# Three edits to a four-layer gated transformer kernel: a semaphore of its own in the third layer's attention, the context attentions written out, and other weights' bookkeeping in the product-key layer

## The chip, the cores and the metric

The kernel runs on one core of one Trainium2 chip. The metric is the device time of one execution, in microseconds (us). Before the change it was 1990.78 us, the median of 3 runs (1990.27 to 1992.15).

## The reference, cut to what matters

Four layers work on x, of 4 sequences of 512 tokens with 128 features, and a context of 4 x 77 tokens. Each layer adds a gated attention and a gated feed-forward part. Everything is float32. The parts that the change touches:

```python
# second and fourth layer: attention of 16 heads of 8 features over the 77 context tokens
attn = softmax(einsum('bhid,bjd->bhij', qh, k) / sqrt(8)); out = einsum('bhij,bjd->bhid', attn, v)
# (the fourth layer adds mask * -9e10 to the scores, and has keys for each head)

# second layer's feed-forward: product keys, 8 heads, 32 x 32 experts, the best 8 by sum of two similarities
sx, ix = top_k(sim[0], 8); sy, iy = top_k(sim[1], 8)
scores, pk = top_k((sx[..., :, None] + sy[..., None, :]).reshape(..., 64), 8)
h = softmax(scores) * gelu_new(einsum('bnd,bnhkd->bnhk', x, down_embed[indices]))
out = einsum('bnhk,bnhkd->bnd', h, up_embed[indices])

# third layer's attention: 16 heads of 64 features over 512 + 77 keys
w = softmax(einsum('bhqd,bhkd->bhqk', q * scale, k * scale)); out = einsum('bhqk,bhkd->bhqd', w, v)
```

## The kernel before

There are eight stages, one after another, each a block in which every engine has its own instruction list in program order. Engines wait for each other by counting semaphores alone; the order of the work is the order in which it is written.

**Attention over the context** (`context_attention`, L882; second and fourth layer). The work is 64 units, each of 128 queries by 4 heads by 77 keys. Eight turns (`TURNS`) have 8 units each. For a unit TensorE makes the scores (L1058), VectorE the negated maxima and the shift (L1146, L1155; with a mask first L1138), ScalarE the exponentials (L1107), TensorE four transposes (L1066), ScalarE the copy out of PSUM (L1113), and for every two units TensorE the sums (L1077). The first and the last turn are written out, and the six between are a hardware loop (`turns`, L1000), in which counts and addresses are computed in registers and each wait is followed by a NOP (`hold`, L54). GpSimd copies the queries of a group of heads into `q_place` (L1038), from which the scores read, and the values into `v_place` (L1040).

**Product keys** (`stage_l1_product_keys`, L1390). Sixteen tiles `t` of 128 tokens. A tile has 8 heads in 4 pairs. The similarities of a tile come from TensorE (`similarity`, L1445) and are copied by ScalarE (`take_scores`, L1502). GpSimd adds the two halves to all 1024 sums of a head, a pair at a time (L1437), into 3 slots. ScalarE takes their exponentials into PSUM (`exponentials`, L1526), where they stand two heads deep. VectorE keeps those at or above the eighth best sum (`choose`, L1579) in 3 slots of a pair. The eighth best is found by VectorE: `rank_keys` takes the best 8 of each half, `rank` the pair sums (L1565) and their best 8 (L1569). TensorE multiplies what is chosen with a diagonal matrix of one over the softmax's total (`turn_weights`, L1459); that turns the weights and divides them at once. `mix` (L1590) multiplies by the activated hidden values, and `up` (L1475) is the last product.

The total is that of the 8 best scores: VectorE subtracts the best (L1571), ScalarE takes the exponential (L1511), VectorE adds and inverts (`invert`, L1574), and ScalarE writes the eight diagonals (`diagonals`, L1514). The orders are:

```python
# TensorE, tile t:  turn_weights 0, 1; up(t - 1); turn_weights 2, 3; similarity(t + 2)
# ScalarE, tile t:  exponentials 0; diagonals(t); take_scores(t + 1); exponentials 1, 2, 3; top_exponentials(t + 1)
# VectorE, tile t:  choose 0; mix(t - 1); choose 1; rank_keys(t + 1); choose 2; rank(t + 1); choose 3; invert(t + 1)
```

**Third layer's attention** (`stage_l2_attention`, L1624). 128 iterations, one for 128 queries of two heads (4 batch entries, 8 pairs of heads, 4 query tiles). TensorE makes the scores of the next iteration (L1775), ten transposes of this one's probabilities in pieces X, Y and Z (L1803; in half of the iterations from the second pair of heads on, two more for inverses, L1810), and the sums of the one before (L1826). Piece X is four chunks of the first head, piece Y the first head's last chunk and three of the second, Z the second's last two. VectorE takes the two maxima (L1919), and ScalarE the two exponentials (L1881) into `probs`. The first head's exponential overwrites what X and the first column of Y read; it waits until piece Y is turned, the second head's until Z is.

Of the kernel before, what the change touches and what calls it, by code (L numbers as in the profile page):

```python
# [11 lines left out]
ALU = mybir.AluOpType  # L12
# [869 lines left out]
def context_attention(k, name, wq, wk, wv, wo, gate, shared_values, q_bias=None, k_bias=None, v_bias=None, o_bias=None,  # L882
# [17 lines left out]
    with ExitStack() as ctx:  # L900
# [5 lines left out]
        q_place, v_place = sb("q_place", [P, GT, SEQ]), sb("v_place", [CTX, GT, R, 32])  # L906
# [120 lines left out]
        with nc.Block(no_gpsimd_drain=True) as block:  # L1027
            @block.gpsimd
            def _(pool):


                pool.sem_inc(scored, U)
                pool.sem_inc(summed, U // 2)
                with pool.Fori(0, TURNS) as turn:
                    for j in range(GT):

                        hold(pool, scored, turn * U + (j + 1) * NT)
                        nc.gpsimd.tensor_copy(q_place[:, j, :], qT[:, bass.ds(turn * GT // G * SEQ, SEQ)]).then_inc(placed, 1)  # L1038
                        hold(pool, summed, turn * (U // 2) + (j + 1) * (NT // 2))
                        nc.gpsimd.tensor_copy(v_place[:, j, :, 0:D],  # L1040
                                              values[:, bass.ds(turn * GT + j, 1)].rearrange("s o r d -> s (o r) d")).then_inc(placed, 1)

            @block.tensor
            def _(pe):
# [5 lines left out]
                def scores(turn, u):  # L1050
                    j, i = u // NT, u % NT
                    if i == 0:

                        hold(pe, placed, (turn * GT + j) * 2 + 1)
# [14 lines left out]
                def sums(turn, duo):  # L1069
                    j, i = duo // (NT // 2), duo % (NT // 2)  # L1070
                    hold(pe, copied, 2 + turn * U + 2 * duo + 2)
                    if i == 0:

                        hold(pe, placed, (turn * GT + j) * 2 + 2)
# [315 lines left out]
def stage_l1_product_keys(k):  # L1390
# [6 lines left out]
    with ExitStack() as ctx:  # L1397
        def sb(n, shape, dt=F32):
# [6 lines left out]
        neg_max, top_exp = sb("neg_max", [P, 2, H]), sb("top_exp", [P, H, TOP])  # L1405
        total, inv_total = sb("total", [P, H]), sb("inv_total", [P, 2, H])
# [6 lines left out]
        (own, multiplied, sim_ready, shifted, top_ready, inv_ready, diag_ready, sums_ready, exp_ready, chosen_ready, turned,  # L1413
         h_ready, active_ready, mixed_ready, out_ready, added, negated) = [k.sem("l1f_" + n) for n in (
            "own", "multiplied", "sim_ready", "shifted", "top_ready", "inv_ready", "diag_ready", "sums_ready", "exp_ready",
# [12 lines left out]
        with nc.Block(no_gpsimd_drain=True) as block:  # L1428
# [15 lines left out]
            def _(pe):  # L1444
# [56 lines left out]
            def _(act):  # L1501
                def take_scores(t):  # L1502
                    act.wait_ge(multiplied, t + 1)
                    if t >= 2:
                        act.wait_ge(sums_ready, (t - 1) * PAIRS)
                        act.wait_ge(shifted, t - 1)
                    nc.scalar.copy(sim[:, t % 2].rearrange("p g k -> p (g k)"), ps[:, SIM, :]).then_inc(sim_ready, 1)

                def top_exponentials(t):
                    act.wait_ge(shifted, t + 1)  # L1510
                    nc.scalar.activation(top_exp[:], top_exp[:], ACT.Exp).then_inc(top_ready, 1)  # L1511
# [30 lines left out]
                top_exponentials(0)  # L1542
# [12 lines left out]
            def _(dve):  # L1555
# [8 lines left out]
                def rank(t):  # L1564
                    chain(nc.vector.tensor_tensor(pair_sums[:].rearrange("p h (a b) -> p h a b", a=TOP),  # L1565
                                                  ranked[:, 0:H, :].unsqueeze(3).broadcast_to([P, H, TOP, TOP]),
                                                  ranked[:, H:2 * H, :].unsqueeze(2).broadcast_to([P, H, TOP, TOP]), ALU.add))
                    for h in range(H):
                        ins = nc.vector.max(top[:, t % 2, h, :], pair_sums[:, h, :])  # L1569
                    chain(ins)  # L1570
                    nc.vector.tensor_tensor(top_exp[:], top[:, t % 2], top[:, t % 2, :, 0].unsqueeze(2).broadcast_to([P, H, TOP]),  # L1571
                                            ALU.subtract).then_inc(shifted, 1)

                def invert(t):  # L1574
                    dve.wait_ge(top_ready, t + 1)
                    chain(nc.vector.tensor_reduce(total[:], top_exp[:], AX.X, ALU.add))
                    nc.vector.reciprocal(inv_total[:, t % 2], total[:]).then_inc(inv_ready, 1)

                def choose(t, p):  # L1579
# [3 lines left out]
                    for h in (2 * p, 2 * p + 1):  # L1583
# [4 lines left out]
                                                       op1=ALU.mult).then_inc(chosen_ready, 1)  # L1588
# [15 lines left out]
                invert(0)  # L1604
                for t in range(T):
# [10 lines left out]
                    if t + 1 < T:  # L1616
                        invert(t + 1)
# [6 lines left out]
def stage_l2_attention(k):  # L1624
# [14 lines left out]
    with ExitStack() as ctx:  # L1639
        def sb(n, shape, dt=F32):  # L1640
# [14 lines left out]
        (projected, act_copied, dve_copied, scored, maxed, expd, turned, dve_took, act_took, summed, taken, inverted, widened,  # L1655
         last_turned, divided, y_ready, y_added) = [k.sem("l2x_" + n) for n in (
            "projected", "act_copied", "dve_copied", "scored", "maxed", "expd", "turned", "dve_took", "act_took", "summed", "taken",
# [64 lines left out]
        with nc.Block(no_gpsimd_drain=True) as block:  # L1722
# [14 lines left out]
            def _(pe):  # L1737
# [958 lines left out]
```

## Time and profile before

| what | value |
|---|---|
| median of 3 runs | 1990.78 us (1990.27 to 1992.15) |
| the profiled execution | 1992.27 us, its span 1990.5 us |
| busy TensorE, VectorE, ScalarE, GpSimd | 1745.1, 1226.9, 966.6, 445.1 us |
| granted TensorE clock over the span | 0.935 |
| second layer's context attention | from about 270 us, 360 its end |
| product keys, main part | 460 to 768 us |
| third layer's attention | 804 to 1437 us |
| fourth layer's context attention | 1472 to 1563 us |

Engines are written PE (TensorE), DVE (VectorE), ACT (ScalarE) and POOL (GpSimd). A row of the timeline has its start and length in us, the engine, the line, the operation, what it writes and reads, and how many instructions are merged in it; in brackets is the idle time of the engine before it and who ended it. In the names, `product_keys` and `early_experts` are large places that later stages use again: in the third layer they hold the probabilities and the queries.

### The profile page before, as it was taken

The page shows a single profiled execution, that of the slowest core. Times are in us where ns is not written, and L with a number is a line of the kernel's source. Part 1 is how long each engine was busy: PE and PEld are TensorE (multiplying, and loading weights), DVE is VectorE, ACT ScalarE, POOL GpSimd, SP SyncE. Part 2 cuts the span into 40 slices and gives each one's busy share as a digit, 9 for nine tenths or more (in the row PEclk, how much of TensorE's full clock was granted, in tenths as well). Part 3 has the DMA queues.
Part 4 walks back from the last instruction along what each step waited for, and adds up shares of the span by engine and source line. Part 5 has one row for each costly group of instructions (what it writes and reads, how often), then busy time and mean ns, then how long its engine had stood idle before and what let it go on. Part 6 is the DMA issues. An engine that isn't in the chain of part 4 may idle for free. (4 is left out here: it accounts for less than half of the span.)

```text
span 1990.5 us, 37382 instructions
## 1 busy us (share of the span) xinstructions
PE 1745.1 (88%) x13308; PEld 1256.4 (63%) x13308; DVE 1226.9 (62%) x2829; ACT 966.6 (49%) x1953; POOL 445.1 (22%) x384
## 2 busy tenths in 40 slices
PE   5769979788999997999999999999879799999664
PEld 3547746677888886677677677667756533333564
DVE  5543377526898894565466366366589777675532
ACT  4123347326666654455455355355448436666222
POOL 2000011125777772000000000000021121210065
PEclk9879989879999998999999999999979879999777
DMA  2300000000000000000000000000020000000022
GB/s 72 148 1 0 0 1 0 1 1 1 1 1 1 1 1 1 1 2 1 1 2 1 1 1 2 1 1 1 26 91 0 1 1 1 1 1 1 1 63 63
DMA packets 18772, 24.77 MB, mean 12 GB/s; under 512 B 2043, under 2 KB 15807, under 8 KB 17855
## 3 DMA queue, kind: packets, MB, share of 16 engines
q1 hardware_dynamic: 17599, 20.66, 3.0%
q0 software_dynamic: 1024, 2.10, 0.4%
q8 instruction: 97, 1.59, 0.3%
q14 instruction: 52, 0.43, 0.1%
HBM read 17.64 MB, written 5.11 MB: 11 GB/s over the span
## 5 line engine op out<-in xcount | busy, mean ns | idle before, releaser
L1881 ACT ACTIVATE product_keys<-ps,l2x_neg_max 128x589 f32<-128x589 f32 x256 | 190.1, 748 | 244.5 <-PE ps L1803 238.4
L1919 DVE TENSOR_REDUCE l2x_neg_max<-ps 128x1 f32<-128x589 f32 x256 | 185.4, 766 | 189.7 <-PE ps L1775 189.7
L1437 POOL TENSOR_TENSOR l1f_sums<-l1f_sim 128x2048 f32<-128x2048 f32 x64 | 238.3, 3735 | 104.7 <-DVE l1f_chosen L1586 88.9
L1470 PE MATMUL ps<-l1f_diagonal,l1f_chosen 128*128 128x128 f32 x2048 | 239.6, 277 | 24.6 <-DVE l1f_chosen L1586 15.2
L1470 PEld LDWEIGHTS ps<-l1f_diagonal,l1f_chosen 128*128 128x128 f32 x2048 | 234.5, 193 | 35.5 <-DVE l1f_chosen L1586 18.1
L2531 DVE TENSOR_REDUCE l3f_neg_max<-ps 128x2 f32<-128x1024 f32 x128 | 153.8, 1223 | 62.3 <-PE ps L2414 58.7
L1775 PE MATMUL ps<-l2x_kT,early_experts 64*128 64x512 f32 (+1 forms) x1024 | 167.6, 445 | 25.3 <-ACT product_keys L1881 22.9
L1586 DVE SCALAR_TENSOR_TENSOR l1f_chosen<-l1f_sums,l1f_top,ps 128x1024 f32<-128x1024 f32 x128 | 157.5, 1271 | 33.5 <-ACT ps L1534 32.7
L1803 PE MATMUL ps<-ident,product_keys 128*128 128x128 f32 (+1 forms) x1280 | 168.0, 278 | 0.2
L1826 PE MATMUL ps<-l2x_probsT,l2x_values 128*64 128x128 f32 (+1 forms) x2560 | 168.0, 277 | 0.0
L1534 ACT ACTIVATE ps<-l1f_sums,l1f_neg_max 128x1024 f32<-128x1024 f32 x128 | 141.7, 1117 | 47.9 <-DVE l1f_chosen L1586 47.3
L1775 PEld LDWEIGHTS ps<-l2x_kT,early_experts 64*128 64x128 f32 x1024 | 88.5, 186 | 121.0 <-issue 63.6
L1733 POOL COPY product_keys<-l2x_inverse 128x512 f32<-128x512 f32 x32 | 19.6, 613 | 627.4 <-DVE l2x_inverse L1939 627.4
L2438 PE MATMUL ps<-l3f_q_place,l3f_k_place 32*128 32x512 f32 x512 | 146.9, 638 | 12.6 <-DVE l3f_neg_max L2531 12.3
L2414 PE MATMUL ps<-l3f_k_place,l3f_q_place 32*128 32x512 f32 x512 | 150.4, 676 | 2.3 <-DVE l3f_neg_max L2531 1.4
L1826 PEld LDWEIGHTS ps<-l2x_probsT,l2x_values 128*64 128x64 f32 (+1 forms) x2560 | 137.3, 137 | 22.5 <-issue 22.5
L1803 PEld LDWEIGHTS ps<-ident,product_keys 128*128 128x128 f32 (+1 forms) x1280 | 138.3, 142 | 11.1 <-ACT product_keys L1881 1.1
L2438 PEld LDWEIGHTS ps<-l3f_q_place,l3f_k_place 32*128 32x128 f32 x512 | 52.1, 185 | 94.0 <-DVE l3f_neg_max L2531 49.2
L1926 DVE COPY l2x_probsT<-ps 128x512 f32<-128x512 f32 x128 | 87.1, 681 | 2.8 <-PE ps L1803 2.8
L840 ACT ACTIVATE l0f_hidden<-ps,w_cols 128x512 f32<-128x512 f32 x64 | 44.0, 687 | 80.0 <-PE ps L791 80.0
L861 DVE SCALAR_TENSOR_TENSOR l0f_acc<-ps,l0f_weights,l0f_acc 128x128 f32 x128 | 36.1, 344 | 65.0 <-PE ps L799 65.0
L1889 ACT COPY l2x_probsT<-ps 128x512 f32<-128x512 f32 x128 | 74.5, 582 | 3.0 <-PE ps L1803 3.0
(433 smaller groups left out, 3127.3 us busy)
## 6 DMA issues: line engine op xcount, KB each, us to landing
early_experts<-in_l0f_w SPq DMA_DIRECT2D x2, 1024.0 KB
early_experts<-in_l3f_w SPq DMA_DIRECT2D x1, 2048.0 KB, 7.7
product_keys<-in_l3f_w SPq DMA_DIRECT2D x1, 2048.0 KB, 14.2
sorted_rows<-zeros SPq DMA_DIRECT2D x1, 1472.0 KB, 17.7
l3m_rows<-sorted_rows SPq DMA_DIRECT2D x4, 320.0 KB, 4.6
product_keys<-in_l1f_wq SPq DMA_DIRECT2D x1, 1024.0 KB, 6.9
product_keys<-in_l1f_wqT SPq DMA_DIRECT2D x1, 1024.0 KB, 8.8
sorted_y<-l3m_y SPq DMA_DIRECT2D x2, 512.0 KB, 3.2
```

What stands on the lines that cost most here:

```text
L1437: nc.gpsimd.tensor_tensor(sums[:, n % SUM_SLOTS].rearrange("p h (i j) -> p h i j", i=K), sim[:, t % 2, h:h + 2, :].unsqueeze(3).broadcast_ ...
L1470: ins = nc.tensor.matmul(TURNED[:, c * P:(c + 1) * P], chosen[:, n % CHOSEN_SLOTS, h % 2, c * P:(c + 1) * P], diagonal[:, t % 2, h, :], st ...
L1534: nc.scalar.activation(exponential_banks(n), sums[:, (t * PAIRS + p) % SUM_SLOTS, h % 2, :], ACT.Exp, bias=neg_max[:, t % 2, h:h + 1]).the ...
L1586: nc.vector.scalar_tensor_tensor(out=chosen[:, q % CHOSEN_SLOTS, h % 2, :], in0=sums[:, q % SUM_SLOTS, h % 2, :], scalar=top[:, t % 2, h, ...
L1775: ins = nc.tensor.matmul(S(j)[:, keys], qT[rows_of(j), hp, i * P:(i + 1) * P], kT[rows_of(j), hp, keys], start=True, stop=True)
L1803: ins = nc.tensor.transpose(ps[0:rows, at, column * P:(column + 1) * P], probs[:, j, c * P:c * P + rows], k.ident[:])
L1826: ins = nc.tensor.matmul(ps[rows_of(j), SUM_BANK, i * P:(i + 1) * P], values[0:rows, c, hp * P + j * D:hp * P + (j + 1) * D], probsT[0:row ...
L1881: nc.scalar.activation(probs[:, j, :], S(j)[:, 0:KEYS], ACT.Exp, bias=neg_max[:, j:j + 1], accum_out=total[:, hp % 2, i, j:j + 1]).then_in ...
L1919: nc.vector.tensor_reduce(neg_max[:, j:j + 1], S(j)[:, 0:KEYS], AX.X, ALU.max, negate=True).then_inc(maxed, 1)
L2414: nc.tensor.matmul(ps[:, S_BANK[r], :], q_place[rows_of(r), n % SLOTS, i * P:(i + 1) * P], k_place[rows_of(r), n % SLOTS, :], start=True, ...
L2438: nc.tensor.matmul(ps[:, bank, :], k_place[rows_of(r), n % SLOTS, c * P:(c + 1) * P], q_place[rows_of(r), n % SLOTS, :], start=True, stop= ...
L2531: nc.vector.tensor_reduce(out, ps[:, 2 * half:2 * half + 2, :], AX.X, ALU.max, negate=True).then_inc(*maxed.up())
```

## The change

Three parts. In the third layer's attention the transpose of the first head's last chunk (`(j, c) == (0, NT)`) counts up a semaphore of its own, `head_turned`, and the first head's exponential waits for that.

```diff
+                            if (j, c) == (0, NT):
+                                ins.then_inc(head_turned, 1)
...
-                            act.wait_ge(turned, 3 * (n - 1) + 2 + j)
+                            act.wait_ge(*((head_turned, n) if j == 0 else (turned, 3 * n)))
```

In both context attentions all eight turns are written out, and the scores read the queries from `qT` without the copy:

```diff
-            body(0, True, False)
-            with eng.Fori(1, TURNS - 1) as turn:
-                body(turn, False, False)
-            body(TURNS - 1, False, True)
+            for turn in range(TURNS):
+                body(turn, turn == 0, turn == TURNS - 1)
...
-                        hold(pool, scored, turn * U + (j + 1) * NT)
-                        nc.gpsimd.tensor_copy(q_place[:, j, :], qT[:, bass.ds(turn * GT // G * SEQ, SEQ)]).then_inc(placed, 1)
...
-                    nc.tensor.matmul(ps[:, u % 4, 0:R * CTX], q_place[:, j, i * P:(i + 1) * P],
+                    nc.tensor.matmul(ps[:, u % 4, 0:R * CTX], qT[:, at:at + P],
```

In the product keys the total of a head comes from the choice itself, as an accumulated output; the subtraction, its exponential and its sum are gone. Inverses, diagonals and their waits go by pairs instead of by tiles:

```diff
                 def turn_weights(t, p):
                     n = t * PAIRS + p
+                    pe.wait_ge(diag_ready, n + 1)
                     if p == 0:
-                        pe.wait_ge(diag_ready, t + 1)
...
-                def diagonals(t):
-                    act.wait_ge(inv_ready, t + 1)
-                    if t >= 2:
+                def diagonals(t, p):
+                    act.wait_ge(inv_ready, t * PAIRS + p + 1)
+                    if p == 0 and t >= 2:
                         act.wait_ge(turned, (t - 1) * PAIRS)
-                    for h in range(H):
+                    for h in (2 * p, 2 * p + 1):
...
                 for t in range(T):
                     exponentials(t, 0)
-                    diagonals(t)
+                    if t >= 1:
+                        diagonals(t - 1, PAIRS - 1)
                     if 1 <= t < T - 1:
                         take_scores(t + 1)
                     for p in range(1, PAIRS):
                         exponentials(t, p)
+                        diagonals(t, p - 1)
                     if t + 1 < T:
-                        top_exponentials(t + 1)
+                        negate(t + 1)
+                diagonals(T - 1, PAIRS - 1)
...
+                    if t >= 2:
+                        dve.wait_ge(negated, t - 1)
                     for h in range(H):
                         ins = nc.vector.max(top[:, t % 2, h, :], pair_sums[:, h, :])
-                    chain(ins)
-                    nc.vector.tensor_tensor(top_exp[:], top[:, t % 2], top[:, t % 2, :, 0].unsqueeze(2).broadcast_to([P, H, TOP]),
-                                            ALU.subtract).then_inc(shifted, 1)
-
-                def invert(t):
+                    ins.then_inc(top_ready, 1)
                     dve.wait_ge(top_ready, t + 1)
-                    chain(nc.vector.tensor_reduce(total[:], top_exp[:], AX.X, ALU.add))
-                    nc.vector.reciprocal(inv_total[:, t % 2], total[:]).then_inc(inv_ready, 1)
...
-                                                       op1=ALU.mult).then_inc(chosen_ready, 1)
+                                                       op1=ALU.mult, accum_out=total[:, t % 2, h:h + 1]).then_inc(chosen_ready, 1)
+                    if t >= 2:
+                        dve.wait_ge(diag_ready, q - 2 * PAIRS + 1)
+                    dve.wait_ge(chosen_ready, 2 * q + 2)
+                    nc.vector.reciprocal(inv_total[:, t % 2, 2 * p:2 * p + 2], total[:, t % 2, 2 * p:2 * p + 2]).then_inc(inv_ready, 1)
```

The `invert` calls in VectorE's order are gone, and `negate` is the second half of what `top_exponentials` was.

## Rows read from the trace of the kernel before

**Rows 1.** Busy time by stretch: window, length, then each engine; PEclk is TensorE's granted clock.
```profile
91.20:94.40 3.20, 3.20 (x10) 2.17 (x11) 1.10 (x3) 0.73 (x2) 0.00 (x0) 0.50 0.00 0
460.00:768.00 308.00, 286.18 (x2344) 268.57 (x2344) 265.35 (x567) 190.52 (x300) 227.07 (x61) 0.99 0.00 1
```

**Rows 2.** Timeline of TensorE in one product-key tile: start, length, idle before in brackets.
```profile
610.83 3.84 PE L1470 MATMUL ps<-l1f_diagonal,l1f_chosen 128*128 128x128 f32 x32 [1.15 <-DVE l1f_chosen L1586]
...
616.23 7.31 PE L1470 MATMUL ps<-l1f_diagonal,l1f_chosen 128*128 128x128 f32 x64
...
630.04 3.73 PE L1470 MATMUL ps<-l1f_diagonal,l1f_chosen 128*128 128x128 f32 x31 [1.14 <-DVE l1f_chosen L1586]
```

**Rows 3.** Timeline of ScalarE in the same tile.
```profile
613.06 2.43 ACT L1519 ACTIVATE l1f_diagonal<-ident,l1f_inv_total 128x128 f32<-128x128 f32 x8
616.43 0.58 ACT L1507 COPY l1f_sim<-ps 128x512 f32<-128x512 f32 x1 [0.94 <-PE ps L1449]
616.91 2.16 ACT L1534 ACTIVATE ps<-l1f_sums,l1f_neg_max 128x1024 f32<-128x1024 f32 x2
```

**Rows 4.** Timeline of VectorE in the same tile.
```profile
612.13 0.20 DVE L1577 RECIPROCAL l1f_inv_total<-l1f_total 128x8 f32<-128x8 f32 x1
...
618.13 2.47 DVE L1586 SCALAR_TENSOR_TENSOR l1f_chosen<-l1f_sums,l1f_top,ps 128x1024 f32<-128x1024 f32 x2 [2.20 <-ACT ps L1534]
620.52 1.58 DVE L1561 MAX8 l1f_ranked<-l1f_sim 128x8 f32<-128x32 f32 x16
622.14 2.47 DVE L1586 SCALAR_TENSOR_TENSOR l1f_chosen<-l1f_sums,l1f_top,ps 128x1024 f32<-128x1024 f32 x2
624.53 0.68 DVE L1565 TENSOR_TENSOR l1f_pair_sums<-l1f_ranked 128x512 f32<-128x512 f32 x1
...
626.39 2.40 DVE L1571 TENSOR_TENSOR l1f_top_exp<-l1f_top 128x64 f32<-128x64 f32 x1
628.71 2.46 DVE L1586 SCALAR_TENSOR_TENSOR l1f_chosen<-l1f_sums,l1f_top,ps 128x1024 f32<-128x1024 f32 x2
```

**Rows 5.** Timeline of GpSimd in the same tile.
```profile
620.75 3.64 POOL L1437 TENSOR_TENSOR l1f_sums<-l1f_sim 128x2048 f32<-128x2048 f32 x1 [1.47 <-DVE l1f_chosen L1586]
624.69 4.02 POOL L1437 TENSOR_TENSOR l1f_sums<-l1f_sim 128x2048 f32<-128x2048 f32 x1 [0.30 <-DVE l1f_chosen L1586]
```

**Rows 6.** The line of the pair sums: lengths min/median/max in ns, first and last start.
```profile
L1565 DVE TENSOR_TENSOR l1f_pair_sums<-l1f_ranked x16: 684/684/2611, 428.0 to 739.8; 128x512 f32<-128x512 f32 x16
```

**Rows 7.** Timeline of TensorE behind a hole in the first layer.
```profile
91.14 0.69 PE L571 MATMUL ps<-ident,l0x_probs 128*128 128x128 f32 x2 [3.28 <-ACT l0x_probs L609]
```

**Rows 8.** Timeline of TensorE in the third layer's attention.
```profile
1054.11 1.31 PE L1803 MATMUL ps<-ident,product_keys 128*128 128x128 f32 x10
...
1056.92 1.31 PE L1775 MATMUL ps<-l2x_kT,early_experts 64*128 64x512 f32 x8 [0.26 <-ACT product_keys L1881]
```

**Rows 9.** Timeline of VectorE there: the two maxima.
```profile
1054.21 1.45 DVE L1919 TENSOR_REDUCE l2x_neg_max<-ps 128x1 f32<-128x589 f32 x2 [1.57 <-PE ps L1775]
```

**Rows 10.** Timeline of ScalarE there.
```profile
1055.30 0.75 ACT L1881 ACTIVATE product_keys<-ps,l2x_neg_max 128x589 f32<-128x589 f32 x1 [2.01 <-PE ps L1803]
1055.95 0.19 ACT L1881 ACTIVATION_READ_ACCUMULATOR product_keys<-ps,l2x_neg_max 128x1 f32 x1
```

**Rows 11.** Who waited for the exponentials of L1881: us in total, times.
```profile
  PE ps L1775: 22.9, 68
```

**Rows 12.** Timeline of TensorE in the second layer's context attention: sums of three pairs.
```profile
278.23 0.64 PE L1077 MATMUL ps<-l1x_probsT,l1x_v_place 77*32 77x256 f32 x8
...
280.87 0.64 PE L1077 MATMUL ps<-l1x_probsT,l1x_v_place 77*32 77x256 f32 x8
...
307.27 0.64 PE L1077 MATMUL ps<-l1x_probsT,l1x_v_place 77*32 77x256 f32 x8
```

**Rows 13.** Timeline at the start of that stage's units.
```profile
270.16 0.61 POOL L1038 COPY l1x_q_place<-l1x_qT 128x512 f32 x1 [9.66 <-SPq L1027]
...
270.82 0.88 PE L1058 MATMUL ps<-l1x_keys,l1x_q_place 128*128 128x308 f32 x1 [5.84 <-POOL l1x_q_place L1038]
```

More of the change, by code:

```diff
@@ L905, in context_attention @@
         values = sb("values", [CTX, N, R, D])
-        q_place, v_place = sb("q_place", [P, GT, SEQ]), sb("v_place", [CTX, GT, R, 32])
+        v_place = sb("v_place", [CTX, GT, R, 32])
         shifted, probs, probsT = sb("shifted", [P, 4, R, CTX]), sb("probs", [P, PLACES, R, CTX]), sb("probsT", [CTX, 2, R, 2, P])
@@ L1033, in _ @@
                 pool.sem_inc(summed, U // 2)
-                with pool.Fori(0, TURNS) as turn:
+                for turn in range(TURNS):
                     for j in range(GT):
-                        hold(pool, scored, turn * U + (j + 1) * NT)
-                        nc.gpsimd.tensor_copy(q_place[:, j, :], qT[:, bass.ds(turn * GT // G * SEQ, SEQ)]).then_inc(placed, 1)
                         hold(pool, summed, turn * (U // 2) + (j + 1) * (NT // 2))
@@ L1051, in scores @@
                     j, i = u // NT, u % NT
-                    if i == 0:
-                        hold(pe, placed, (turn * GT + j) * 2 + 1)
+                    at = (turn * GT + j) // G * SEQ + i * P
                     hold(pe, shift_ready, turn * U + u + 1)
                     mine = keys[:].rearrange("p b h s -> p (b h s)")[:, bass.ds((turn * GT + j) * (R * CTX), R * CTX)]
-                    nc.tensor.matmul(ps[:, u % 4, 0:R * CTX], q_place[:, j, i * P:(i + 1) * P],
+                    nc.tensor.matmul(ps[:, u % 4, 0:R * CTX], qT[:, at:at + P],
                                      mine, start=True, stop=True).then_inc(scored, 1)
@@ L1072, in sums @@
                     if i == 0:
-                        hold(pe, placed, (turn * GT + j) * 2 + 2)
+                        hold(pe, placed, turn * GT + j + 1)
                         hold(pe, out_copied, turn * GT + j + 1)
@@ L1404, in stage_l1_product_keys @@
         pair_sums, top = sb("pair_sums", [P, H, TOP * TOP]), sb("top", [P, 2, H, TOP])
-        neg_max, top_exp = sb("neg_max", [P, 2, H]), sb("top_exp", [P, H, TOP])
-        total, inv_total = sb("total", [P, H]), sb("inv_total", [P, 2, H])
+        neg_max, total, inv_total = sb("neg_max", [P, 2, H]), sb("total", [P, 2, H]), sb("inv_total", [P, 2, H])
         diagonal = sb("diagonal", [P, 2, H, P])
@@ L1412, in stage_l1_product_keys @@
         assert len(active) == T
-        (own, multiplied, sim_ready, shifted, top_ready, inv_ready, diag_ready, sums_ready, exp_ready, chosen_ready, turned,
+        (own, multiplied, sim_ready, top_ready, inv_ready, diag_ready, sums_ready, exp_ready, chosen_ready, turned,
          h_ready, active_ready, mixed_ready, out_ready, added, negated) = [k.sem("l1f_" + n) for n in (
-            "own", "multiplied", "sim_ready", "shifted", "top_ready", "inv_ready", "diag_ready", "sums_ready", "exp_ready",
+            "own", "multiplied", "sim_ready", "top_ready", "inv_ready", "diag_ready", "sums_ready", "exp_ready",
             "chosen_ready", "turned", "h_ready", "active_ready", "mixed_ready", "out_ready", "added", "negated")]
@@ L1505, in take_scores, with negate @@
                         act.wait_ge(sums_ready, (t - 1) * PAIRS)
-                        act.wait_ge(shifted, t - 1)
+                        act.wait_ge(top_ready, t - 1)
                     nc.scalar.copy(sim[:, t % 2].rearrange("p g k -> p (g k)"), ps[:, SIM, :]).then_inc(sim_ready, 1)
-                def top_exponentials(t):
-                    act.wait_ge(shifted, t + 1)
-                    nc.scalar.activation(top_exp[:], top_exp[:], ACT.Exp).then_inc(top_ready, 1)
+                def negate(t):
+                    act.wait_ge(top_ready, t + 1)
                     nc.scalar.activation(neg_max[:, t % 2, :], top[:, t % 2, :, 0], ACT.Copy, scale=-1.0).then_inc(negated, 1)
-                def diagonals(t):
-                    act.wait_ge(inv_ready, t + 1)
-                    if t >= 2:
+                def diagonals(t, p):
+                    act.wait_ge(inv_ready, t * PAIRS + p + 1)
+                    if p == 0 and t >= 2:
                         act.wait_ge(turned, (t - 1) * PAIRS)
-                    for h in range(H):
+                    for h in (2 * p, 2 * p + 1):
                         ins = nc.scalar.activation(diagonal[:, t % 2, h, :], k.ident[:], ACT.Copy, scale=inv_total[:, t % 2, h:h + 1])
@@ L1541, in _ @@
                         take_scores(1)
-                top_exponentials(0)
+                negate(0)
                 act.wait_ge(active_ready, T)
@@ L1603, in _ @@
                 rank(0)
-                invert(0)
                 for t in range(T):
@@ L1654, in stage_l2_attention @@
         total, inverse = sb("total", [P, 2, NT, 2]), sb("inverse", [P, 2, NT, 2])
-        (projected, act_copied, dve_copied, scored, maxed, expd, turned, dve_took, act_took, summed, taken, inverted, widened,
+        (projected, act_copied, dve_copied, scored, maxed, expd, head_turned, turned, dve_took, act_took, summed, taken, inverted, widened,
          last_turned, divided, y_ready, y_added) = [k.sem("l2x_" + n) for n in (
-            "projected", "act_copied", "dve_copied", "scored", "maxed", "expd", "turned", "dve_took", "act_took", "summed", "taken",
+            "projected", "act_copied", "dve_copied", "scored", "maxed", "expd", "head_turned", "turned", "dve_took", "act_took", "summed", "taken",
             "inverted", "widened", "last_turned", "divided", "y_ready", "y_added")]
```

2 lines of the change are left out of this document (removed).

## The prediction, made before the change was run

> **What bounds the kernel now.** I read the stage table first, then each changed stage one engine at a time, following what ends each engine's wait. In the second layer's product-key stage (460 to 768 us) TensorE is busy 286 of 308 us, VectorE 265, ScalarE 191, GpSimd 227 [rows 1]. It repeats every 19.2 us (610.83 to 630.04) [rows 2], once for each of 16 tiles. TensorE has one hole in a tile, 1.14 to 1.15 us ahead of the last pair's weight turning (`turn_weights(t, 3)`), and it waits there for VectorE's `choose(t, 3)` [rows 2]. So TensorE's work is about 18.1 us and the tile is set by a ring through several engines, which the rows let us walk. I count from ScalarE's copy in `take_scores`, 616.43, which waits for the end of TensorE's `similarity` [rows 3]. The exponentials of pair 1 start 0.48 later, VectorE's `choose(t, 1)` at 1.70, `rank_keys` at 4.09, `choose(t, 2)` at 5.71, the pair sums at 8.10, the subtraction at 9.96, `choose(t, 3)` at 12.28 [rows 4], and TensorE takes its first head at 13.61 [rows 2]. From there 3.7 us of turning, the similarity product, and the next copy.
>
> In the third layer's attention an iteration takes 4.06 us (2.81 of it from transposes at 1054.11 to scores at 1056.92) and TensorE idles 0.26 of it, until the second exponential ends [rows 8]. The first exponential starts at 1055.30, having waited 2.01 us for transposes [rows 10], while its maximum was long there: the two maxima start at 1054.21 and take 1.45 together, 0.77 for the first [rows 9].
>
> In the attentions over the context TensorE repeats a pair of units every 2.64 us [rows 12].
>
> **The change: third layer's attention.** The first exponential now needs the first head's five transposes, not all eight of pieces X and Y. Transposes come every 0.124 us (ten in 1.31, the last one's tail of 0.2 included) [rows 8], so the fifth is done near 1054.95. Next in line is then the maximum: 1054.21 + 0.77, and 0.1 to hand over, is 1055.08 against 1055.30. I take 0.22 us an iteration where TensorE idled. Of 124 iterations 68 had a visible idle, 22.9 us in all [rows 11]; the other 56 (with inverse transposes between) can win only what is left of their hole, about 0.1. 68 x 0.22 + 56 x 0.12 = 21.7; I take 22 less. Ends: nothing (if the maximum's latency eats it), and 22.9 + 56 x 0.12 = 30.
>
> **Both context attentions.** Written out or looped is the same for TensorE: the first, written-out turn has 278.23 to 280.87, 2.64 us; and 280.87 to 307.27, across the loop's entry and several of its turns, is 26.40, ten times 2.64 [rows 12]. So registers, branches and the extra NOPs hide behind TensorE's matmuls, and their removal brings nothing. The removed q_place copies lay on the path once a stage: GpSimd's first copy runs 270.16 to 270.77 and the first scores start at 270.82, having waited for it [rows 13]. That is 0.66 us, plus a little of block entry: 1.5 us less for both stages. The later 15 copies of a stage run beside TensorE's work. Ends: 0 and 4 less; on the other side, longer code could cost some microseconds of fetching, but the straight-line stages above keep their step to 0.01 us.
>
> **Product keys: what goes.** The subtraction, 2.40 us on the ring [rows 4], with ScalarE's small exponential, the sum and the one reciprocal beside it. Taken alone this would close TensorE's whole hole: 14 x 1.15 = 16 us less.
>
> **Product keys: what comes.** (1) `turn_weights(t, 0)` waited for the eight diagonals of the tile, which were written a tile early. Now it waits for pair 0's own two, and ScalarE writes those behind `take_scores(t+1)` and `exponentials(t, 1)`. `take_scores(t+1)` waits for `similarity(t+1)`, and in TensorE's order that product stands directly ahead of `turn_weights(t, 0)`. TensorE can't have the diagonals early, whatever runs ahead. It waits for the copy (0.48 to the next start), two exponentials (2.16) and two diagonals (eight take 2.43 at 0.39 each, so 0.29 apart, two 0.68) [rows 3]: ready at 3.3, where it started at -0.20 [rows 2]: a new hole of 3.5 us in each of 14 tiles (t = 1 to 14).
> (2) Each `choose` ends with a wait on itself and a reciprocal. A reciprocal started at 612.13, 0.03 behind the end of what it waited for, and let the next start after 0.12 [rows 4]. With the full length of a choose (2.47) this moves `rank_keys` from 4.09 to 4.32, and `choose(t, 2)` to 5.94, ending at 8.41.
> (3) Here the order of two operations turns. Before, the pair sums started at 624.53 and GpSimd's next sums at 624.69; the GpSimd one took 4.02 us where others take 3.64 [rows 5], so it stood still while the pair sums ran. In tile 0, with GpSimd already running, the pair sums took 2611 ns against 684 [rows 6], and the small subtraction always ended about when GpSimd did (626.39 + 2.40 = 628.79; 624.69 + 4.02 = 628.71). Now GpSimd may start at 8.49 (0.08 behind the choose's end, as before), the pair sums only at 8.41 + 0.03 + 0.12 = 8.56. I take GpSimd as first: it runs to 12.13, the pair sums to 12.81, the maxima 1.18 more to 13.99, `choose(t, 3)` to 16.46.
> (4) `turn_weights(t, 3)` now needs pair 3's diagonals, behind `exponentials(t+1, 0)`, whose second head waits for the last choose: 16.46, 0.1 to hand over, 1.1 (half of 2.16) and 0.68 is 18.35 within rounding. It was 13.61. TensorE itself would be there at 3.3 + 12.67 (its work from 616.23 to the hole at 628.90) = 16.0, so it has a second hole of 2.4 us, and the ring is 18.35 - 13.61 = 4.74 us longer.
> (5) The accumulated output on 128 chooses: no row has it on VectorE. Bounds: nothing, and 0.19, the length of ScalarE's accumulator read [rows 10]. Six heads lie on the ring; with 0.05 each, 0.3 a tile (0 to 1.1).
>
> Sum of the stage: 14 x (4.74 + 0.3) = 70 us more; the first and last tiles' ends cancel within 2 us.
>
> The Trainium skill (SBUF — State Buffer, "Who interferes with whom") says that a VectorE instruction with two SBUF inputs contends with a GpSimd one that reads SBUF, and that whoever issues first holds the ports for the whole instruction; by that rule the trace's 4.02 and 2611 agree. With that rule and a reversed order of issue the stall is the one taken above; were VectorE still first, it is the rival below. The skill (VectorE: DVE Perf Modes, "Two Vector instructions with no wait between them") also calls an op that writes out its accumulator two instructions; by it (5) is above nothing, which no row here shows.
>
> **TensorE's clock.** It is granted in full in this stage (0.99) [rows 1]. A hole of 3.28 us at 88 us [rows 7] was followed by a stretch at 0.50, the lower level, at 91.2 to 94.4 [rows 1]. The new 3.5 us hole is as long, so up to 3.2 us may run at 1.2 GHz, 1.6 to 1.7 us lost a tile. In the forecast this fits into the second hole (2.4 us).
>
> **Sum.** +70 - 22 - 1.5 = +46.5. The profiled execution took 1992.27 us (span 1990.5, 1.8 around it): 2038.8; the median shown is 1.5 lower, 1990.78: 2037.
>
> **Rivals.** A. VectorE wins the ports again. Then the pair sums end at 9.24, the last choose at 12.89, the diagonals at 14.8; TensorE is the last at 16.0, 2.4 later than 13.61, and the clock's 1.7 is bare: 14 x 4.1 = 57, with the rest 2025. For it: the orders are only 0.07 us apart. B. The same with the clock kept at full: 14 x 2.4 = 34, 2001. C. The second hole also lowers the clock, so that turning and similarity behind it run slow: 14 x 1.6 = 22 more, 2059. For it: two holes in 24 us; against it: 2.4 is shorter than the hole of rows 7. D, on the other side: the diagonals are early enough after all, because ScalarE gets to them before it has to take scores. Then TensorE's hole closes by the removed subtraction, -16 - 22 - 1.5 = -40, 1951. The point from which it decides is whether the 2 diagonals of pair 0 start before the copy of `take_scores`; ScalarE's idle of 0.94 ahead of that copy [rows 3] speaks for room there, the written order against. E. The change does not do what it says in the third layer (the maximum is later than I think): 2059 with the rest.
>
> **Chances.** Forecast 0.50, A 0.20, B 0.08, C with E 0.12, D 0.10. The range from 2005 to 2060 leaves out D and B and little above. A measurement tells about 0.2%, 4 us, from no change: faster 0.10 (D), within 0.03 (the low edge of B with a larger win in the attention), slower 0.87.
>
> **What would show it.** TensorE's `turn_weights(t, 0)` waiting about 3.5 us for the diagonals and `turn_weights(t, 3)` about 2.4, a tile of 24 us; pair sums at about 4.2 us instead of 0.68; scores in the third layer every 3.84 us (3.94 with inverse transposes); context pairs still at 2.64. A tile near 18 us would make the prediction wrong from its first step, one at 21.6 to 23.3 would mean that the port order stayed.

## The result, and the profile after

The changed kernel takes 2029.88 us (median of 4, 2026.05 to 2031.19) against 1990.72 for the kernel before in the same rounds: 1.0196 times, 95% interval 1.0184 to 1.0208, so 39 us slower. The forecast was 2037, range 2005 to 2060.

The head of the page of the changed kernel, to be read against the table of before: TensorE is busy about as long (1761.9 us against 1745.1) in a span 37 us longer.

```profile
span 2027.7 us, 35783 instructions
...
PE 1761.9 (87%) x13308; PEld 1276.4 (63%) x13308; DVE 1244.9 (61%) x2973; ACT 962.6 (47%) x1937; POOL 423.4 (21%) x352
```

Where the 37.3 us of span come from, cut at operations that both traces have:

| stretch | before | after | difference |
|---|---|---|---|
| start to the last sums of the second layer's context attention | 358.33 | 357.72 | -0.6 |
| from there to the product keys' first copy of scores | 67.48 | 63.99 | -3.5 |
| to the first turned weights | 37.69 | 38.54 | +0.9 |
| to the end of the last `up` | 306.68 | 372.93 | +66.2 |
| to the third layer's first scores | 34.35 | 35.22 | +0.9 |
| its scores to its last sums | 622.99 | 597.09 | -25.9 |
| to the fourth layer's first scores | 45.30 | 45.75 | +0.4 |
| its context attention | 88.30 | 87.36 | -0.9 |
| the rest | 429.34 | 429.13 | -0.2 |

A part of a microsecond in the first row says little: the second layer's first scores begin anywhere between 266.7 and 270.9 us in the 13 profiled kernels, although no edit touches the work ahead of them.

**One product-key tile.** TensorE after: start, length, what it is, and the idle time before it. It answers to [rows 2].

```profile
597.78 1.02 PE L1441 MATMUL ps<-l1f_sim_shift,ones 128*128 128x512 f32 x2
602.14 9.04 PE L1462 MATMUL ps<-l1f_diagonal,l1f_chosen 128*128 128x128 f32 x64 [3.34 <-ACT l1f_diagonal L1510]
...
617.08 3.84 PE L1462 MATMUL ps<-l1f_diagonal,l1f_chosen 128*128 128x128 f32 x32 [0.53 <-ACT l1f_diagonal L1510]
```

Both holes are where the forecast put them, and both wait for diagonals: 3.34 us ahead of `turn_weights(t, 0)`, which had none before, and 0.53 ahead of `turn_weights(t, 3)`. The 64 instructions of the first two pairs take 9.04 us where they took 7.31. Behind the hole the granted clock (third figure from the end, as in [rows 1]) is mostly at its lower level, 0.59 from 602.2 to 605.6, and from 606 on it is 0.98:

```profile
602.20:605.60 3.40, 3.40 (x19) 3.40 (x20) 3.26 (x20) 2.60 (x4) 2.42 (x1) 0.59 0.01 2
606.00:611.00 5.00, 5.00 (x45) 5.00 (x45) 4.90 (x6) 2.85 (x4) 4.42 (x2) 0.98 0.01 3
```

ScalarE in the same tile, to be read against [rows 3]:

```profile
598.84 0.59 ACT L1499 COPY l1f_sim<-ps 128x512 f32<-128x512 f32 x1 [5.65 <-PE ps L1441]
599.32 2.16 ACT L1525 ACTIVATE ps<-l1f_sums,l1f_neg_max 128x1024 f32<-128x1024 f32 x2
601.41 0.68 ACT L1510 ACTIVATE l1f_diagonal<-ident,l1f_inv_total 128x128 f32<-128x128 f32 x2
...
614.17 2.24 ACT L1525 ACTIVATE ps<-l1f_sums,l1f_neg_max 128x1024 f32<-128x1024 f32 x2 [1.19 <-DVE l1f_chosen L1576]
616.35 0.68 ACT L1510 ACTIVATE l1f_diagonal<-ident,l1f_inv_total 128x128 f32<-128x128 f32 x2
622.67 0.59 ACT L1499 COPY l1f_sim<-ps 128x512 f32<-128x512 f32 x1 [5.65 <-PE ps L1441]
```

The copy waits 5.65 us for TensorE's similarity, and TensorE then waits for what stands behind that copy: 0.48, 2.16 and 0.68 us of ScalarE's work. At 614.17 begin the next tile's exponentials, and behind them the last pair's diagonals, which TensorE takes at 617.08. From copy to copy a tile is 23.83 us (12 of the 13 steps between 23.76 and 23.84, one 24.16), 4.62 more than before.

VectorE and GpSimd meet at the pair sums; VectorE's rows first, against [rows 4]:

```profile
606.03 1.28 DVE L1576 SCALAR_TENSOR_TENSOR l1f_chosen<-l1f_sums,l1f_top,ps 128x1024 f32<-128x1024 f32 x1
607.24 0.08 DVE L1576 DVE_READ_ACCUMULATOR l1f_chosen<-l1f_sums,l1f_top,ps 128x1 f32 x1
607.42 0.17 DVE L1582 RECIPROCAL l1f_inv_total<-l1f_total 128x2 f32<-128x2 f32 x1
607.50 4.08 DVE L1559 TENSOR_TENSOR l1f_pair_sums<-l1f_ranked 128x512 f32<-128x512 f32 x1
```

GpSimd in the same stretch, against [rows 5]:

```profile
607.40 3.64 POOL L1429 TENSOR_TENSOR l1f_sums<-l1f_sim 128x2048 f32<-128x2048 f32 x1 [0.58 <-DVE l1f_chosen L1576]
```

GpSimd starts 0.10 us earlier and runs its plain 3.64 us; the pair sums, 0.68 long before, take 4.08: from 607.50 past GpSimd's end at 611.04 and then their own 0.5 us. Before, it was GpSimd that took 4.02. The accumulated output is an instruction of its own.

**The third layer's attention.** ScalarE after, against [rows 10]: what the first exponential waits for has changed from transposes to the maximum.

```profile
1088.87 0.76 ACT L1874 ACTIVATE product_keys<-ps,l2x_neg_max 128x589 f32<-128x589 f32 x1 [1.89 <-DVE l2x_neg_max L1912]
...
1092.64 0.76 ACT L1874 ACTIVATE product_keys<-ps,l2x_neg_max 128x589 f32<-128x589 f32 x1 [1.72 <-DVE l2x_neg_max L1912]
```

The grouped lines say it for the whole stage; TensorE's idle time for the exponentials was 22.9 us [rows 11]:

```profile
L1874 ACT ACTIVATE product_keys<-ps,l2x_neg_max 128x589 f32<-128x589 f32 x256 | 190.3, 749 | 217.7 <-DVE l2x_neg_max L1912 217.7
...
L1766 PE MATMUL ps<-l2x_kT,early_experts 64*128 64x512 f32 (+1 forms) x1024 | 167.6, 445 | 5.0 <-ACT product_keys L1874 4.9
```

### The profile page after: what moved, and what is told of

The parts are those of the page before. It is cut to its first block and busy times, and to the rows that moved or that the text cites. A ratio compares the mean times of both kernels' runs of the same rounds, so it can differ in the third digit from the quotient of the medians.

```text
span 2027.7 us, 35783 instructions
## 1 busy us (share of the span) xinstructions
PE 1761.9 (87%) x13308; PEld 1276.4 (63%) x13308; DVE 1244.9 (61%) x2973; ACT 962.6 (47%) x1937; POOL 423.4 (21%) x352
## 5 line engine op out<-in xcount | busy, mean ns | idle before, releaser
L1462 PE MATMUL ps<-l1f_diagonal,l1f_chosen 128*128 128x128 f32 x2048 | 265.0, 294 | 64.3 <-ACT l1f_diagonal L1510 62.9
L1462 PEld LDWEIGHTS ps<-l1f_diagonal,l1f_chosen 128*128 128x128 f32 x2048 | 257.9, 209 | 79.1 <-ACT l1f_diagonal L1510 77.6
L1429 POOL TENSOR_TENSOR l1f_sums<-l1f_sim 128x2048 f32<-128x2048 f32 x64 | 232.9, 3652 | 173.7 <-DVE l1f_chosen L1576 157.9
```

What stands on the lines that cost most here:

```text
L1429: nc.gpsimd.tensor_tensor(sums[:, n % SUM_SLOTS].rearrange("p h (i j) -> p h i j", i=K), sim[:, t % 2, h:h + 2, :].unsqueeze(3).broadcast_ ...
L1462: ins = nc.tensor.matmul(TURNED[:, c * P:(c + 1) * P], chosen[:, n % CHOSEN_SLOTS, h % 2, c * P:(c + 1) * P], diagonal[:, t % 2, h, :], st ...
```

## The experiments

The theory: in the product keys three orders cost, none of them VectorE's new work. The diagonals stand behind a copy that waits for TensorE; the last pair's diagonals stand behind the next tile's exponentials; and the pair sums lose the ports that VectorE and GpSimd share to GpSimd. The rivals: VectorE's added instructions, or TensorE's clock. First the parts alone. "The kernel before" is measured again beside each run, so its median moves between 1990.0 and 1991.0 us.

### e1: the third layer's semaphore alone

The kernel before with these lines of the change:

```diff
+                            if (j, c) == (0, NT):
+                                ins.then_inc(head_turned, 1)
...
+                            act.wait_ge(*((head_turned, n) if j == 0 else (turned, 3 * n)))
```

> The kernel before with the third layer's semaphore alone. Theory (the first head's exponential becomes bound by its maximum instead of the transposes): scores step 3.83 to 3.94 us instead of 4.06, the stage 25.9 us shorter as in the changed kernel, 1965 us in all. Rival (part of those 26 us came from elsewhere, such as another phase of the clock): 1970 or more.

Measured: 1964.59 us, 0.9873 (0.9857 to 0.9889), 25.4 us faster. The stage takes 597.12 us against 622.99, as in the changed kernel. TensorE in e1:

```profile
1049.97 1.31 PE L1775 MATMUL ps<-l2x_kT,early_experts 64*128 64x512 f32 x8
...
1053.92 1.31 PE L1775 MATMUL ps<-l2x_kT,early_experts 64*128 64x512 f32 x8
...
1057.69 1.31 PE L1775 MATMUL ps<-l2x_kT,early_experts 64*128 64x512 f32 x8
```

A step with inverse transposes takes 3.95 us and a plain one 3.77, both 4.06 before: 68 x 0.29 + 56 x 0.11 = 25.9. The theory stands.

### e2 and e9: the context attentions written out, without and with the copies

```diff
-            with eng.Fori(1, TURNS - 1) as turn:
+            for turn in range(TURNS):
...
-                        nc.gpsimd.tensor_copy(q_place[:, j, :], qT[:, bass.ds(turn * GT // G * SEQ, SEQ)]).then_inc(placed, 1)
```

e2 has both edits, e9 the first alone.

> The kernel before with both context attentions written out and read from qT alone. Theory: TensorE's step of 2.64 us stays, each stage starts 0.7 to 0.9 us earlier, 1989 us. The 3.5 us that the changed kernel wins between 358 and 426 us belong to the granted clock there; if a shift of the start by 0.9 us is what brings them, 1985.5 us. Rival (the hardware loop cost time): under 1984.

> The kernel before with the context attentions written out, but the queries still copied to q_place. Question: behind that stage the kernels without the context edits took 67.3 to 67.5 us from its last sums to the product keys' first copy, those with them 64.0, with TensorE at the lower clock for 41.0 and 30.5 us of it. If writing out brings it: 64.0 here, the start as late as before (scores 0.6 to 0.7 us behind GpSimd's copy). If only the earlier start of the scores brings it: 67.4 here.

Measured: e2 1987.46 us, 0.9989 (0.9979 to 0.9998), 2.5 us faster; e9 1989.78 us, 0.9993 (0.9984 to 1.0002), no difference that can be told. Single executions of one kernel lie up to 7 us apart here (e2 1984.55 to 1991.3), so what follows is read from the traces, one execution of each kernel, and not from the medians. Behind the second layer's context attention e9 takes 67.49 us and e2 63.99. So the 3.5 us come with the removed copies, not with writing out. They are clock. The same stretch of the kernel before, last sums to the product keys' first copy (columns as in [rows 1], the granted clock third from the end):

```profile
358.33:425.81 67.48, 52.15 (x313) 45.25 (x306) 27.03 (x102) 7.65 (x17) 7.70 (x6) 0.70 0.00 1
```

and of the changed kernel:

```profile
357.72:421.71 63.99, 48.66 (x313) 42.14 (x306) 27.01 (x102) 7.53 (x16) 7.71 (x6) 0.76 0.00 1
```

The same 313 matrix instructions are busy 3.49 us longer at 0.70 than at 0.76. All nine kernels that read the queries from `qT` took 63.97 to 64.09 us here, the four that copy them 67.33 to 67.50. Half of it is in the first 64 transposes behind the stage, with the same idle time ahead of them in the kernel before and in the changed one:

```profile
359.87 8.85 PE L1203 MATMUL ps<-ident,l1x_outT 128*128 128x128 f32 x64 [1.16 <-PEq L1027]
```

```profile
359.25 7.18 PE L1196 MATMUL ps<-ident,l1x_outT 128*128 128x128 f32 x64 [1.15 <-PEq L1025]
```

They take 8.84 or 8.85 us in the four kernels and 7.18 in the nine. Why the copies, the last of which begins 14 us earlier (345.28), have this effect is open.

The loop was not free everywhere. In the second layer the pairs come every 2.64 us in all kernels, but in the fourth layer 27 of them take 72.1 to 72.2 us in the three kernels with the loop (before, e1, e3) and 71.28 in the ten without it, e9 with its copies among them. At the start of a stage both edits count: from the last write to `qT` to the first scores it is 1.55 us before, 1.18 in e9 and 0.83 in e2 and the changed kernel, in both stages.

### e3: the product keys alone

The kernel before with the product-key hunks of the diff shown above.

> The kernel before with the product-key edits alone. Theory: tiles of 23.83 us against 19.21, 14 of them, and 2 us at the ends: 66 more, 2057 us. Rival (the parts don't add up, since the clock of one stage depends on where the other ends): outside 2050 to 2062.

Measured: 2057.52 us, 1.0338 (1.0321 to 1.0355), 67.5 us slower, tiles of 23.83 us. The parts add up: +67.5 - 25.4 - 2.5 = +39.6, and the change as a whole is +39.2. (e10 below adds up less well.)

### e4: take_scores behind pair 0's diagonals

The changed kernel, with ScalarE's order altered:

```diff
-                    if 1 <= t < T - 1:
-                        take_scores(t + 1)
                     for p in range(1, PAIRS):
                         exponentials(t, p)
                         diagonals(t, p - 1)
+                        if p == 1 and 1 <= t < T - 1:
+                            take_scores(t + 1)
```

> The changed kernel with one edit in ScalarE's order: take_scores(t+1) stands behind pair 1's exponentials and pair 0's diagonals. Theory (the gate through similarity, the copy and two exponentials makes TensorE's 3.34 us hole): that hole goes; choose(t, 1) starts about 2.2 us earlier against the copy, the pair sums still lose the port, and the last pair's diagonals come at 16.05 where TensorE is at 12.5, so a hole of 3.5 us stands there. A tile of 21.6 us if the clock stays, 23.3 if it falls behind that hole: 1999 to 2022 us. Rival (VectorE's longer work, the accumulator reads and waits on itself, sets the tile): no change, 2030 us.

Measured: 2009.55 us, 1.0095 (1.0078 to 1.0112) to the kernel before, 20 us faster than the changed kernel. Tiles of 21.5 and 23.2 us mixed. TensorE in one tile:

```profile
614.70 3.73 PE L1462 MATMUL ps<-l1f_diagonal,l1f_chosen 128*128 128x128 f32 x32
618.62 3.84 PE L1462 MATMUL ps<-l1f_diagonal,l1f_chosen 128*128 128x128 f32 x32 [0.19 <-ACT l1f_diagonal L1510]
...
630.84 5.47 PE L1462 MATMUL ps<-l1f_diagonal,l1f_chosen 128*128 128x128 f32 x32 [3.02 <-ACT l1f_diagonal L1510]
```

The first hole is gone with one moved instruction: pair 0 starts at 614.70 without idle time. The loss is now one hole of 3.02 us ahead of the last pair, and behind it the 32 instructions take 5.47 us in this tile, 3.84 in others. VectorE's work is unchanged, so it was not what made the first hole.

### e5: the pair sums ahead of pair 2's reciprocal

The changed kernel, with the pair sums issued directly behind the second head's choice:

```diff
                                                        op1=ALU.mult, accum_out=total[:, t % 2, h:h + 1]).then_inc(chosen_ready, 1)
+                    if p == 2 and t + 1 < T:
+                        add_pairs(t + 1)
                     if t >= 2:
                         dve.wait_ge(diag_ready, q - 2 * PAIRS + 1)
```

> The changed kernel with the pair sums issued ahead of pair 2's wait and reciprocal, so that VectorE asks for the ports before GpSimd. Theory: the pair sums take 0.68 us again instead of 4.08, the last pair's diagonals are early, and TensorE's work with its low-clock stretch becomes the bound: only the 0.53 us hole goes, tiles of 23.3 us, 2022.5 us. Rival (the port stall is the main loss): 3.4 us a tile, 1982 us. Rival (the order of issue doesn't decide the port): no change.

Measured: 2010.43 us, 1.0103 (1.0084 to 1.0121), 19.5 us faster than the changed kernel and 12 more than expected. VectorE in e5:

```profile
624.92 0.69 DVE L1559 TENSOR_TENSOR l1f_pair_sums<-l1f_ranked 128x512 f32<-128x512 f32 x1
```

and GpSimd:

```profile
625.08 4.03 POOL L1429 TENSOR_TENSOR l1f_sums<-l1f_sim 128x2048 f32<-128x2048 f32 x1 [0.58 <-DVE l1f_chosen L1578]
```

The order is reversed again, 0.69 and 4.03 us: who issues first decides. The second hole is gone. What the expectation missed is the clock: it took the lower level behind every hole, but of the 13 steps from tile to tile five are 21.41 us, seven 23.03 and one 24.11, each with a hole of 3.34 us.

### e6 and e11: work for TensorE in the first hole

```diff
                         if t >= 1:
                             pe.wait_ge(mixed_ready, t)
+                            for _ in range(26):
+                                nc.tensor.transpose(TURNED[:, 0:P], k.ident[:], k.ident[:])
                         else:
                             pe.wait_ge(active_ready, T)
+                    pe.wait_ge(diag_ready, n + 1)
```

e6 is e5 with this, e11 the changed kernel with it.

> As the one before, with 26 transposes of the identity into TensorE's bank of turned weights ahead of each tile's first wait for diagonals, so that TensorE works through its hole; what they write is overwritten. Theory (the low clock behind the hole costs 1.7 us a tile): granted clock 1.0 in the stage, tiles of 3.3 + 12.67 + 5.59 = 21.6 us, 1999 us. Rival (the work behind the hole is slow for another reason): tiles of 23.3 as without them, or longer.

> The changed kernel with 26 transposes in TensorE's first hole of each tile, as in the run with the pair sums first; what they write is overwritten. Theory (the forecast's step: the low clock behind the first hole is hidden by the second, because the last pair's diagonals set the tile): granted clock 1.0, the hole ahead of turn_weights(t, 3) grows from 0.53 to 2.2 us, the tile stays 23.8, 2030 us. Rival (the low clock is bare): tiles of 22.2, 2007 us.

Measured: e6 1994.71 us, 1.0021 (1.0012 to 1.0031), every tile 21.41 us; e11 2033.57 us, 1.0223 (1.0205 to 1.0240), with tiles of 23.83 us as without the transposes; only its last step is longer (25.36). In both the granted clock of 480 to 720 us is 1.00, where the changed kernel has 0.93. TensorE in e11:

```profile
597.57 3.00 PE L1457 MATMUL ps<-ident 128*128 128x128 f32 x26
601.08 7.41 PE L1464 MATMUL ps<-l1f_diagonal,l1f_chosen 128*128 128x128 f32 x64 [0.51 <-ACT l1f_diagonal L1512]
...
616.00 3.84 PE L1464 MATMUL ps<-l1f_diagonal,l1f_chosen 128*128 128x128 f32 x32 [2.16 <-ACT l1f_diagonal L1512]
```

The 64 instructions are back at 7.41 us, and the 1.6 us so won is idle time in front of the last pair: 2.16 against 0.53. So in the change the low clock costs nothing, as the ring through VectorE is longer. Without the port stall it costs 1.6 us in the tiles that have it, and e6 is 15.7 us faster than e5.

### e7: both orders

e4 and e5 together.

> The changed kernel with both edits of order: take_scores late and the pair sums first. Theory: both holes close, the last pair's diagonals come at 12.6 after the copy and TensorE at 12.5, tiles of 18.2 us, 2029.9 - 14 x 5.6 = 1951 us, faster than both kernels. Rival (VectorE's added work is what costs): 2000 us or more.

Measured: 1951.81 us, 0.9808 (0.9791 to 0.9824), faster than both kernels, tiles of 18.25 us. All of the change's added instructions are in it; the 78 us between it and the changed kernel are made by two places in the written order. TensorE has no hole over 0.19 us, and VectorE's pair sums take 0.69:

```profile
602.84 3.73 PE L1462 MATMUL ps<-l1f_diagonal,l1f_chosen 128*128 128x128 f32 x32
606.76 3.84 PE L1462 MATMUL ps<-l1f_diagonal,l1f_chosen 128*128 128x128 f32 x32 [0.19 <-ACT l1f_diagonal L1510]
610.44 1.95 PE L1472 MATMUL ps<-w_l1f_up,l1f_mixed 128*128 128x128 f32 x16
612.23 7.31 PE L1462 MATMUL ps<-l1f_diagonal,l1f_chosen 128*128 128x128 f32 x64
```

The rival of VectorE's work falls. The two orders do not simply add: each alone gave 20 us, because with either one left TensorE still has a hole of 3.0 to 3.3 us in a tile and in 8 of 14 tiles the lower clock behind it. The third order of the theory, the last pair's diagonals behind the next tile's exponentials, stands unchanged in e7 and costs nothing that the rows show there; no run moved it alone.

### e8 and e10: the totals by ScalarE, and the control without any product-key edit

e10 is the kernel before with the attention and context edits. e8 is e10 with this:

```diff
-                    nc.scalar.activation(top_exp[:], top_exp[:], ACT.Exp).then_inc(top_ready, 1)
                     nc.scalar.activation(neg_max[:, t % 2, :], top[:, t % 2, :, 0], ACT.Copy, scale=-1.0).then_inc(negated, 1)
+                    act.wait_ge(negated, t + 1)
+                    for h in range(H):
+                        ins = nc.scalar.activation(top_exp[:, h, :], top[:, t % 2, h, :], ACT.Exp, bias=neg_max[:, t % 2, h:h + 1],
+                                                   accum_out=total[:, h:h + 1])
+                    ins.then_inc(top_ready, 1)
```

VectorE's subtraction and sum are gone.

> The kernel before with the attention semaphore and the written-out context attentions, and in the product keys only the subtraction taken off VectorE: ScalarE takes the eight best scores' exponentials head by head with its bias and its accumulated total (eight small instructions). Theory: the ring is 2.4 us shorter, TensorE's work of 18.1 us is the bound, 14 x 1.1 = 16 us less than the 1964 us of the two other edits: 1948 us. Rival (the eight instructions delay the next tile's exponentials): 1955 to 1964 us.

> The changed kernel without the product-key edits (attention semaphore and written-out context attentions). Theory (the parts add up): 1990.8 - 25.9 for the attention - 2.6 for the context stages, 1962 us. Rival (they share a gain): 1966 or more. The kernel with ScalarE's totals is measured beside it by the same step of 17.8 against 19.2 us a tile: 14 x 1.4 = 20 us apart.

Measured: e10 1959.41 us, 0.9839 (0.9826 to 0.9853); e8 1941.99 us, 0.9763 (0.9745 to 0.9780), the fastest of all, 49 us under the kernel before and 88 under the changed one. Its tiles take 17.80 us. TensorE in e8:

```profile
617.95 1.02 PE L1442 MATMUL ps<-l1f_sim_shift,ones 128*128 128x512 f32 x2
618.81 7.31 PE L1463 MATMUL ps<-l1f_diagonal,l1f_chosen 128*128 128x128 f32 x64
625.95 1.95 PE L1473 MATMUL ps<-w_l1f_up,l1f_mixed 128*128 128x128 f32 x16
627.74 7.31 PE L1463 MATMUL ps<-l1f_diagonal,l1f_chosen 128*128 128x128 f32 x64
634.88 1.02 PE L1441 MATMUL ps<-l1f_sim_weights,XNT 128*128 128x512 f32 x2
```

No idle time is left: the tile is TensorE's work. e8 and e10 are 17.4 us apart, where 14 x 1.4 was 20: the first turned weights come 39.8 us behind the first copy of scores instead of 37.9 (TensorE idles 9.33 us ahead of them instead of 7.43), since the first tile has nothing to hide the eight exponentials. e10 is 31.5 us faster than the kernel before, while e1 and e2 gave 27.9 together. The 3.6 us between them are not explained; the spread of single executions and of the start, 4 us, is as large.

## Why the prediction was right, and where its steps were off

**Product keys, first hole.** Forecast: diagonals ready at 3.3 behind the copy, a hole of 3.5. Measured: 602.14 - 598.84 = 3.30, idle 3.34. e4 shows the cause: without the copy in front, no hole.

**Second hole and the ring.** Forecast: the last pair at 18.35 behind the copy, 4.74 later than before. Measured: 617.08 - 598.84 = 18.24, 4.63 later. Its pieces came as worked out: `choose(t, 2)` at 5.99 (5.94), pair sums at 8.66 (8.56), their end at 12.74 (12.81).

**The ports.** The forecast had GpSimd ahead by 0.07 us; it was ahead by 0.10. The pair sums' 4.08 us and e5's reversal show it. The Trainium skill (SBUF — State Buffer, "Who interferes with whom") says the one that issues first keeps the other out for the whole instruction. The two pairs of lengths, 4.08 with 3.64 and 0.69 with 4.03, agree but for 0.14 us: the pair sums end 0.54 us behind GpSimd where they are 0.68 long, and GpSimd loses 0.39 us where they ran 0.53 beside it.

**The accumulated output.** This term was too large. The forecast gave 0.05 us a head and 0.3 a tile on top of the ring. The read takes 0.08 us, lies under the end of the choice and moves the next choice by nothing that the rows show (1.21 us from one to the next in the changed kernel). With the longer wait of the reciprocal behind it (0.10 us behind the read's end instead of 0.03) it is inside the 4.63. So the stage's main stretch is 66.2 us longer, 14 x 4.63 = 65 with the ends, not 70.

**The clock.** Forecast: up to 1.7 us a tile, hidden in the second hole. e11 shows both: 1.6 us, and nothing won when it is given back. The second hole, 2.4 us without the low clock in the forecast, is 2.16 in e11 and 0.53 in the changed kernel. Rival C (the second hole lowers the clock too) did not happen: behind the second hole the 32 instructions take 3.84 us, as in the kernel before. Rival A's price was put too high: with the ports turned (e5) the low clock came in 8 of 14 tiles only, and the whole took 2010 us, not 2025.

**The third layer.** The mechanism was right, the size was not. The step of a plain iteration was put at 0.22 us less and measured 0.29: the maximum reaches ScalarE 0.81 us behind VectorE's start in e1, where 0.77 + 0.1 was taken. With 0.11 on the others that is 25.9 us instead of 22.

**The context attentions.** The 1.5 us of the forecast are there, as the two starts: 0.7 us each. One step failed: "written out or looped is the same for TensorE" was read in the second layer and holds there, but in the fourth the loop cost 0.9 us (e9). That the rows -0.6 and -0.9 of the table sum to 1.5 as well is chance. What the sum lacked besides is the 3.5 us of clock behind the second layer's stage. It was no step of the forecast at all: nothing in it asked what the removed copies do to TensorE's clock in later stages.

Together: the product keys' three stretches came to 0.9 + 66.2 + 0.9 = 68 us for 70, the attention to 26 for 22, and the clock behind the context attention brought 3.5 that were not in the sum; 46.5 became 37.3 in the profiled spans and 39.2 in the medians. All the misses made the kernel faster than forecast, so none hid another, and the forecast is 7 us too long.

**Rival D** (faster, 1951, if the diagonals are early enough after all) needed another written order than the change has; e7 gives it that order, and takes 1951.81 us. That the two numbers meet is luck: D had 16 us for the product keys and 22 for the attention, where e7's tiles are 0.96 us shorter than before, 13 us in all, and the attention gives 26 and the clock behind the context attention 3.5.

## What to carry to other kernels

When a wait is made finer, look at what stands in front of the producer on its engine: the diagonals of one pair need less than those of eight, but stood behind a copy that itself waits for the consumer's engine, and one moved line was worth 20 us, both moves together 78. Where two engines share a port, compare the times at which both will ask for it: a start 0.10 us earlier (forecast 0.07) decided a stall of 3.4 us a tile. An operation that is 2.4 us long in a trace and 64 columns wide may be a wait in disguise: the subtraction ended 0.08 or 0.09 us behind a GpSimd instruction all 16 times. Moved to an engine with idle time (e8), the work cost 1.9 us once, ahead of the first tile, and nothing in a tile.

## What the runs showed of the hardware

The lower clock does not follow every hole of the same length. In the changed kernel it came behind the 3.34 us hole in all 14 tiles, with a tile of 23.83 us; in e5, with the same hole, in 8 of 14; and in e4, behind holes of 3.0 us, in 8 of 14 too, but not behind its single hole of 3.34. In the changed kernel's stage the granted clock is:

```profile
480.00:720.00 240.00, 199.56 (x1480) 184.60 (x1480) 185.48 (x463) 120.27 (x183) 145.11 (x40) 0.93 0.00 1
```

And taking the copies out of one stage changed what the clock costs in a later one by 3.5 us, the same way in all nine kernels that had it, although the first scores of that stage began anywhere between 266.7 and 270.9 us.
